# A two-stage feature-interaction kernel on eight cores: order of spreads, shape of folds, earlier sums and copies, first products by blocks

**Trace summary.** One profiled execution on the slowest core, in us unless ns is written; L12 is line 12 of the kernel. 1 busy time (PEld: TensorE's weight loads), 2 busy tenths in 40 slices (PEclk: granted clock), 3 DMA queues, 4 the chain that ended last, 5 costly groups with the idle time before them and its releaser, 6 DMA issues.

```text
span 248.0 us, 2478 instructions; the slowest of 8 cores (242.9 to 248.0 us)
## 1 busy us (share of the span) xinstructions
PE 219.2 (88%) x840; PEld 139.8 (56%) x840; DVE 202.4 (82%) x203; ACT 110.6 (45%) x146; POOL 185.5 (75%) x108
## 2 busy tenths in 40 slices
PE   4995699748999699399999999897989999998995
PEld 1693244214545355256775776575657777775664
DVE  4459685989787997659999978999998799999721
ACT  2710481201311452546257843824586368437402
POOL 4736874860747736999998997994999969949920
PEclk9999999997999999989999999999999999999999
DMA  5993000500496075001830480085007503700000
GB/s 92 245 324 111 3 9 5 83 13 1 130 171 173 8 169 123 0 0 44 179 65 0 125 155 9 0 191 95 0 0 191 98 0 34 138 0 0 0 0 0
DMA packets 11207, 18.50 MB, mean 75 GB/s; under 512 B 2680, under 2 KB 4610, under 8 KB 10940
## 3 DMA queue, kind: packets, MB, share of 16 engines
q1 hardware_dynamic: 9468, 17.91, 31.4%
q0 software_dynamic: 1728, 0.45, 2.1%
HBM read 6.17 MB, written 0.00 MB: 25 GB/s over the span
## 4 chain that ended last, share of the span: by engine, by line
PE 30%; DVE 26%; POOL 11%; issue 10%; DMA 8%; SPq 8%; another core or an unknown queue 3%; ACT 3%; DVEq 0%; ACTq 0%; POOLq 0%
PE cur L883 21%; DVE zz L659 15%; DMA vv<-s0h 5%; POOL emb L379 5%; POOL pl L389 4%; SPq L350 4%; DVE spread L667 3%; PE spread L810 3%; SPq L357 3%; POOL rest L394 2%; DMA emb<-in_tbl,ids_s 1%; DVE dl L673 1%; PE spread L854 1%; DMA wt<-in_sel_hi 1%
## 5 line engine op out<-in xcount | busy, mean ns | idle before, releaser
L389 POOL TENSOR_TENSOR pl<-zz,ph 128x1536 fp32r<-128x1536 f32 (+3 forms) x42 | 125.2, 3014 | 12.4 <-ACT ph L498 12.4
L659 DVE TENSOR_TENSOR zz<-spread,vv 128x1536 f32<-128x1536 f32 (+1 forms) x40 | 72.6, 1814 | 11.2 <-PE spread L854 4.9
L379 POOL DMA_INDIRECT emb<-in_tbl,ids_s x54 | 53.0, 982 | 36.6 <-issue 13.1
L498 ACT ACTIVATE ph<-zz 128x1536 fp32r<-128x1536 f32 (+3 forms) x42 | 54.2, 1293 | 55.4 <-DVE zz L659 48.8
L883 PE MATMUL cur<-ph,w1h 128*128 128x512 f32 x93 | 39.5, 424 | 5.3 <-POOL pl L389 5.3
L883 PE MATMUL cur<-pl,w1h 128*128 128x512 f32 x93 | 37.1, 399 | 0.0
L883 PE MATMUL cur<-ph,w1l 128*128 128x512 f32 x93 | 36.9, 397 | 0.0
L505 ACT ACTIVATE dh<-spread 128x512 fp32r<-128x512 f32 (+1 forms) x42 | 24.8, 590 | 22.2 <-DVE spread L667 15.9
L883 PE MATMUL cur<-zz,w1s 128*128 128x512 f32 x64 | 31.5, 616 | 1.9 <-issue 1.9
L883 PE MATMUL cur<-zz,w 117*128 117x512 f32 x70 | 33.0, 599 | 0.2 <-issue 0.2
L659 DVE TENSOR_TENSOR zz<-spread,aa 117x1536 f32<-117x1536 f32 (+2 forms) x16 | 28.5, 1784 | 3.1 <-issue 1.6
(11 more groups left out here) (114 smaller groups left out, 253.4 us busy)
## 6 DMA issues: line engine op xcount, KB each, us to landing
vv<-s0h SPq DMA_DIRECT2D x30, 256.0 KB
aa<-aa SPq DMA_DIRECT2D x18, 234.0 KB
w1s<-in_w SPq DMA_DIRECT2D x1, 1280.0 KB
wt<-in_wts SPq DMA_DIRECT2D x1, 1024.0 KB
vv<-in_small SPq DMA_DIRECT2D x4, 240.0 KB
emb<-in_tbl,ids_s POOLq DMA_INDIRECT x54
aa<-in_small SPq DMA_DIRECT2D x2, 240.0 KB
w<-in_w0a SPq DMA_DIRECT2D x1, 448.0 KB
```

The costliest lines, as they stand in the source:

```text
L379: nc.gpsimd.indirect_dma_start(emb[:, t, f, :], None, tables[f], bass.IndirectOffsetOnAxis(ap=ids_s[:, t, f:f + 1], axis=0),).then_inc(row ...
L389: nc.gpsimd.tensor_tensor(pl[0:rows, p, 0:n, :], zz[0:rows, u % ZRING, 0:n, :], ph[0:rows, p, 0:n, :].bitcast(f32), ALU.subtract).then_inc ...
L498: nc.scalar.activation(ph[0:rows, p, 0:n, :], zz[0:rows, u % ZRING, 0:n, :], ACT.Copy).then_inc(high_p, 1)
L659: nc.vector.tensor_tensor(zz[0:rows, u % ZRING, 0:n, :], one, other, ALU.mult).then_inc(zz_made, 1)
```

**Timings so far.**

| | us |
|---|---|
| median of 3 runs | 251.51 (250.09 to 255.82) |
| profiled execution, slowest core | 249.7 |
| span of its slowest core (core 5) | 248.0 |
| spans of the other cores | 242.9 to 246.9 |
| TensorE matmul busy | 219.2 (88%) |
| VectorE busy | 202.4 (82%) |
| GpSimd busy | 185.5 (75%) |
| ScalarE busy | 110.6 (45%) |

**Computes.**

```python
e = jnp.stack([tbl_f[ids[:, f]] for f in range(39)], axis=1)      # 2048 x 39 x 16
# two layers of products of all pairs, contracted with W0 and W1, per column d of the 16
z0 = jnp.einsum('bid,bjd->bdij', x0, x0).reshape(B, D, F0 * F0)
cur0 = jax.nn.relu(jnp.einsum('bdk,kl->bld', z0, W0))             # 128 outputs
next_h, direct0 = jnp.split(cur0, 2, axis=1)
z1 = jnp.einsum('bid,bjd->bdij', x0, next_h).reshape(B, D, F0 * Fk)
cur1 = jax.nn.relu(jnp.einsum('bdk,kl->bld', z1, W1))
result = jnp.concatenate([direct0, cur1], axis=1)
z = jnp.sum(result, axis=-1)                                      # sum over the 16 columns
# then a small network of three layers on [z, dense_ctx]
h = jnp.maximum(h @ W_top1 + b_top1, 0.0); h = jnp.maximum(h @ W_top2 + b_top2, 0.0)
y = h @ W_top3
```

**Change tried.**

- In a unit with `f` and `d` blocks (from unit 3 on, up to the fourth from the end), the spread of unit u+4 is put behind the fp32 terms of unit u, inside `contract`. In other units it stays ahead of them.
- `fold` becomes one `tensor_reduce` with a strided view, except for the very last one.
- `add_up1(c)` is put ahead of `product(u)` instead of behind `product_d(u)`. `rest_d` of unit 1 has no exception any more.
- `take_x` and `take_a` are at SLOT+2 and SLOT+3 in every slot.
- At the start, the spread of unit 0 goes ahead of the shifts; VectorE copies one shifted block of chunk 0 and ScalarE two; the products of units 0 and 1 are made in three and two instructions, and the contraction waits for each by a new semaphore `blocks_made`. `copy_a(1)`, the shifts of chunk 1 and the spread of unit 2 are put between the contractions of units 0 and 1, and three matmuls that kept TensorE busy are left out.
- Ways: unit 4 has four `f`. Units 14 and 15 become `fffd` (from `ppfd` and `pppd`), unit 17 `pfff` (from `ppff`), unit 20 `ppfd` (from `pppd`).
- The split of W0 into `w0l` on VectorE is at unit 7, not 5.
- The gates (8, 3), (11, 3) become (8, 2), (11, 2), and (13, 2) is added.

```diff
     [(["fff", "ffff"], None)]
-    + [(["fff", "ffff"], ["fffd"] * T1)]
-    + [(["ffd", "fffd"], ["fffd", "fffd", "fffd", "ppfd", "pppd"])]
-    + [(["pff", "ppff"], ["pppd", "pppf", "pppd", "pppf", "pppd"])]
+    + [(["fff", "ffff"], ["ffff"] + ["fffd"] * (T1 - 1))]
+    + [(["ffd", "fffd"], ["fffd"] * T1)]
+    + [(["pff", "pfff"], ["pppd", "pppf", "ppfd", "pppf", "pppd"])]
...
-W0_AT, W1_AT = FIRST_O[0] + 1, FIRST_O[0]
+W0_AT, W1_AT = FIRST_O[0] + 3, FIRST_O[0]
...
-GATES = [(0, 9), (2, 5), (4, 3), (5, 3), (6, 3), (7, 2), (8, 3), (9, 3), (10, 2), (11, 3), (12, 3)]
+GATES = [(0, 9), (2, 5), (4, 3), (5, 3), (6, 3), (7, 2), (8, 2), (9, 3), (10, 2), (11, 2), (12, 3), (13, 2)]
...
+def late_spread(u):
+
+    return B0 < u < U - AHEAD and "f" in UNITS[u][3] and "d" in UNITS[u][3]
...
-        SHIFT_BANKS = [[cur0, cur1, spread[2]], [cur1, copied_x, spread[3]]]
+        SHIFT_BANKS = [[cur1, spread[2], spread[3]], [cur1, copied_x, spread[3]]]
+        BY_VECTOR = [1, 2]
...
-                        if u == SLOT[c] + (AHEAD - 1 if c else 2):
+                        if u == SLOT[c] + 2:
                             take_x(c + 2)
-                        if u == SLOT[c] + (AHEAD if c else 3):
+                        if u == SLOT[c] + 3:
                             take_a(c + 2)
...
+                    if u == 0:
+
+                        for v in range(2):
+                            if v:
+                                dve.wait_ge(shift_by_act, v)
+                            nc.vector.tensor_tensor(zz[0:rows, 0, v, :], spread[0][0:rows, :], aa[0:rows, v, :],
+                                                    ALU.mult).then_inc(blocks_made, 1)
...
+                    if (t, rows) != (TILES - 1, L):
+                        nc.vector.tensor_reduce(feat[0:rows, t * TILE:(t + 1) * TILE],
+                                                sums[0:rows, :].rearrange("p (d b) -> p b d", b=TILE),
+                                                AX.X, ALU.add).then_inc(done, 1)
+                        return
...
+                    for c in range(CHUNKS - 1):
+                        if u == LAST_O[c] + 1 + AHEAD:
+                            add_up1(c)
                     product(u)
-                    if u and u - 1 != LAST_B[0]:
+                    if u:
                         rest_d(u - 1)
                     product_d(u)
...
                     for n, (w, x, ready) in enumerate(terms):
+                        if n == ways.count("f") and late_spread(u):
+                            make_spread(u + AHEAD)
...
+                pe.wait_ge(copies_taken, 1)
+                make_spread(0)
+                shift(0)
                 copy_a(0)
-                shift(0)
-                for u in range(B0):
-                    make_spread(u)
+                make_spread(1)
                 copy_x(1)
...
                 for u in range(U):
+                    if u == LAST_B[0]:
+                        copy_a(1)
+
+                        pe.wait_ge(shift_by_dve, BY_VECTOR[0])
+                        pe.wait_ge(shift_by_act, SHIFTED - BY_VECTOR[0])
+                        shift(1)
+                        make_spread(B0)
...
-                    elif B0 < u < U - AHEAD:
+                    elif B0 < u < U - AHEAD and not late_spread(u):
                         make_spread(u + AHEAD)
```

More of the change, by code:

```diff
@@ L466, in take_a, with take_shift @@
                     nc.scalar.activation(aa[0:ROWSA, V0 - 1, :], copied_a[0:ROWSA, :], ACT.Copy).then_inc(copies_taken, 1)
-                def take_shift(c):
-                    act.wait_ge(shift_made, SHIFTED * (c + 1))
-                    nc.scalar.activation(aa[0:ROWS0, SHIFTED - 1, :], SHIFT_BANKS[c][-1][0:ROWS0, :], ACT.Copy).then_inc(shift_by_act, 1)
+                def take_shift(c, v):
+                    act.wait_ge(shift_made, SHIFTED * c + v + 1)
+                    nc.scalar.activation(aa[0:ROWS0, v, :], SHIFT_BANKS[c][v][0:ROWS0, :], ACT.Copy).then_inc(shift_by_act, 1)
                 def make_h(c):
@@ L546, in _ @@
                 take_x(0)
+                for v in range(BY_VECTOR[0], SHIFTED):
+                    take_shift(0, v)
                 take_a(0)
-                take_shift(0)
                 take_x(1)
@@ L625, in take_shifts @@
                         dve.wait_ge(zz_made, LAST_B[c - 1] + 1)
-                    for v, bank in enumerate(SHIFT_BANKS[c][:-1]):
+                    for v, bank in enumerate(SHIFT_BANKS[c][:BY_VECTOR[c]]):
                         dve.wait_ge(shift_made, SHIFTED * c + v + 1)
@@ L643, in product @@
                         else:
-                            dve.wait_ge(shift_by_dve, (SHIFTED - 1) * (c + 1))
-                            dve.wait_ge(shift_by_act, c + 1)
-                        dve.wait_ge(copies_taken, 2 * c + 2)
+                            dve.wait_ge(shift_by_dve, sum(BY_VECTOR[:c + 1]))
+                            if u:
+                                dve.wait_ge(shift_by_act, SHIFTED * (c + 1) - sum(BY_VECTOR[:c + 1]))
+                        if u:
+                            dve.wait_ge(copies_taken, 2 * c + 2)
                     else:
@@ L656, in product @@
                         dve.wait_ge(groups_done, u - ZRING + 1)
+                    if u == 0:
[4 more added lines that the diff above has]
+                                                    ALU.mult).then_inc(blocks_made, 1)
+                        dve.wait_ge(shift_by_act, 2)
+                        nc.vector.tensor_tensor(zz[0:rows, 0, 2, :], spread[0][0:rows, :], aa[0:rows, 2, :],
+                                                ALU.mult).then_inc(zz_made, 1)
+                        return
+                    if u == 1:
+                        two = spread[1][0:rows, :].unsqueeze(1).to_broadcast([rows, 2, CHUNK])
+                        nc.vector.tensor_tensor(zz[0:rows, 1, 0:2, :], two, aa[0:rows, 0:2, :], ALU.mult).then_inc(blocks_made, 1)
+                        nc.vector.tensor_tensor(zz[0:rows, 1, 2:4, :], two, aa[0:rows, 2:4, :], ALU.mult).then_inc(zz_made, 1)
+                        return
                     one = spread[u % AHEAD][0:rows, :].unsqueeze(1).to_broadcast([rows, n, CHUNK])
@@ L769, in _ @@
                             add_up0(c)
-                    for c in range(CHUNKS - 1):
-                        if u == LAST_O[c] + 1 + AHEAD:
-                            add_up1(c)
                     if u == LAST_B[Q - 1] + 1 + AHEAD:
@@ L780, in _ @@
                 add_up1(CHUNKS - 1)
-                fold(1, sum1, feat1, L, sums1_made, 4, feat1_made)
+                fold(1, sum1, feat1, L, sums1_made, 1, feat1_made)
                 for m in range(1, M1 // 128, 2):
@@ L819, in copy_x @@
                     if c == 2:
-                        pe.wait_ge(shift_by_dve, 2 * (SHIFTED - 1))
+                        pe.wait_ge(shift_by_dve, sum(BY_VECTOR))
                     for d in range(DQ):
@@ L869, in contract @@
                         if ways[v] == "f":
-                            terms.append((w, zz[:, u % ZRING, v, :], (zz_made, u + 1)))
+                            made = (zz_made, u + 1)
+                            if u < B0 and v < 2:
+                                made = (blocks_made, 3 if u else v + 1)
+                            terms.append((w, zz[:, u % ZRING, v, :], made))
                             continue
```

17 lines of the change are left out of this document (6 added, 11 removed).

**Estimate beforehand.** TensorE's order was taken as the path, interrupted by waits, with GpSimd close behind. The terms summed to 17.6 us, taking the profiled 249.7 to 232.1; the forecast was placed at 233.0 us, range 228 to 241.

**After the run.** The kernel now needs 6.6% less time.

| | before | after |
|---|---|---|
| median, us | 253.15 (250.09 to 255.86, 10 runs) | 236.95 (234.44 to 239.76, 10 runs) |
| ratio | | 0.934, 95% interval 0.928 to 0.941 |
| profiled execution, us | 249.7 | 236.79 |
| span of its slowest core | 248.0 (core 5) | 235.2 (core 7) |
| median of the eight spans | 245.4 | 227.8 |

The account below looks back on a forecast made before the run.

Parts of the forecast that it names:

- The start, 6.0 us: Up to unit 5: block products, fp32 unit 4 and W0's later split save 6.0 us (bounds 4.5 and 7.9).
- 1.7 us for the earlier start: First product: VectorE copies and multiplies one block instead of three, so TensorE may start 1.7 us sooner.
- Sum at unit 11, 2.3 us: Before unit 11: `add_up1(0)` ahead of the product lets unit 11 follow unit 10 directly, saving 2.3 us.
- Ways of units 11 to 16, 4.9 us: Units 14 and 15 as `fffd` avoid waiting for `pl`; the stretch falls from 22.79 to 17.9 us, saving 4.9.
- 0.8 us to spare, no cost: Unit 16's first `p` term: gathered rows and splits were to be ready 0.8 us before TensorE needs them.
- rival 1: At unit 16: a late gate signal makes TensorE wait 2.5 us and the clock fall; result 237, chance 0.18.
- Two more conversions, +0.3 us: Units 17 and 20: their changed ways were to cost 0.3 us together.
- Sums in the slots, 0.85, 0.7 and 0.95: Three later slots, waits like unit 25's: the sooner sum saves 0.85, 0.7 and 0.95 us.
- Folds, 2.0 and 1.3 us, the first 0: Three folds cut from 5.4 to 1.0 us: first hidden, second saves 2.0 (units 35, 36), third 1.3.
- Late spread, 0: Units with `f` and `d`: spread behind fp32 terms counted as nothing, at worst 2.6 us once per such unit.
- The copies a step sooner, +1.1 us: `take_x` and `take_a` in five slots: 0.2 us reserved each, a 1.1 us cost; earlier DMA gain counted hidden.
- Last stretch, 1.3 us: Last five units: the shorter third fold cuts 16.71 us to 15.4, saving 1.3 us.

Follow-up runs that it names:

- e4: The changed kernel with `add_up1` put behind `product_d` again, so the sum comes later; 239.35 us (one run).
- e5: The changed kernel with units 14 and 15 as `ppfd` and `pppd` again; 241.86 us (one run).
- e6: The changed kernel with the last gates sooner, so the last two gathers go one unit earlier; 235.63 us (one run).
- e11: The kernel before with the short folds alone; 246.01 us (one run) against 253.15 for the kernel before.
- e1: The changed kernel with all four folds in two instructions again; 247.27 us (two runs).
- e2: The changed kernel with every spread of unit u+4 ahead of the contraction of unit u again; 236.88 us (two runs).
- e7: The changed kernel with `take_x` and `take_a` at SLOT+3 and SLOT+4 again; three runs of 240.05, 240.82 and 258.29 us.
- e10: The changed kernel with the gates of e6 and unit 51 as `ppfd` instead of `pppd`; 241.75 us (6 runs).
- e12: The changed kernel with the products of units 0 and 1 in one instruction each; 236.55 us (one run).

**Why the prediction was right, and where it missed.**

- **The start, 6.0 us: right by its mean, rough on the slowest core.** Medians gave 6.8 (6.35 for the median core), core 5 5.2. The 1.7 us for the earlier start (1.6 on core 5) and the 1.1 us of moved matmuls are both there: 0 to 1 grew from 2.68 to 3.73. What I missed is its spread. I kept one late signal of 2 us as a cost on core 5. On core 7 it cost 5.2 us (1 to 5 is 22.4 against 17.2 undelayed), of which 3.4 is the clock that fell behind it; core 5, late by as much and at full clock, took 19.7. Before, the same late signal was there (core 7 copied `h` 2.1 us after contraction 1) and did not show: its stretch 1 to 5 took 23.0 us, and those of cores 0 to 3, which had none, 22.4 to 23.6. As I read it, the wait for `dl` covered it. This widening is why the slowest core fell by 12.8 us and the median core by 17.6; it is of the size by which the likeliest value was too low.
- **Sum at unit 11, 2.3 us: right in size**, 2.3 by the medians, `e4` gives the same. Its net was less, as 0.8 went into the next gap.
- **Ways of units 11 to 16, 4.9 us: mechanism and size right, the gates missed.** `e5` puts the ways at 5.9; `e6` puts the stretch at 17.87 to 17.94. The ledger's 2.2 by medians is less than core 5's 3.3 because the term was read on core 5, whose stretch of 22.79 us was 1.4 above the median of 21.37. The failed step is "0.8 us to spare, no cost". The rows came 6.8 us after unit 12's end on core 0 (79.6 to 86.38), where I estimated 5.1; and the first to need them is `copy_x(4)`, 1.6 us ahead of the `p` term at which I looked (101.07 to 102.68 on core 7). This was rival 1 in place, but smaller (1.4 us in place of 2.5, no fall of the clock, no late signal needed).
- **Two more conversions, +0.3 us:** -0.2 by medians, +0.4 on core 5. Too small to judge.
- **Sums in the slots, 0.85, 0.7 and 0.95:** the ledger shows 0.8, 1.1 beside the fold's 2.0, and 1.4; `e4` gives 0.65, 0.2 and 0.55. Each is a share of a slot that several edits shorten.
- **Folds, 2.0 and 1.3 us, the first 0: right for the kernel before** (`e11`: 2.0, 1.25, 0.2) **and wrong for the changed one** (`e1`: 4.5, 0.55, 3.3). "The first is hidden" failed: what hid it was VectorE's lead, and the change itself takes 2.6 to 3.3 us of that lead away, about half of it by the earlier `take_a`. The prediction named that wait and what is queued behind it (`ph`, `dh`, `rest_d`), but priced it for `ph` alone and never set it against the fold that comes next on VectorE. The instruction itself took 1.06 to 1.10 us (forecast 1.03), in place of 2.87 + 3.48. The Trainium skill (SBUF — State Buffer, "Who interferes with whom") says that a reduction does not contend with GpSimd's reads; the trace agrees, with 1.10 us beside running subtractions.
- **Late spread, 0: missed by 1.3 us**, a gain (`e2`). I had priced only the delay of the later product, not the wait for `dl` that it takes away from ahead of the fp32 terms of units 5 and 6 (0.33 us ahead of unit 5 on core 4, and with the copy and the spread around it 0.75 in all).
- **The copies a step sooner, +1.1 us: wrong in sign by about 5 us** (`e7`: -4). I called the earlier DMA chain hidden behind VectorE's lead. As I read the waits of `e7`, there is no such lead once the stalls are out: `copy_a` waits for the copy, and what hangs on it by the DMAs comes late in turn (VectorE's waits for `vv` are 3.3 us between 120 and 166 us, against 2.4 in `e6`). The size is measured, this path is an argument.
- **Last stretch, 1.3 us: 0.55.** The 15.4 that I named is what the fold alone gives in the kernel before (`e11`, 15.43). In the changed kernel it gives 16.13. Either of two edits brings the rest back: the sum at its old place (`e4`, 15.32) or one unit's way (`e10`, 15.43). So 0.8 us of this term went into the sum that now comes sooner.

The sum came out near -17 because the errors cancelled, which is luck: too much for the ways (gates) and the last fold, too little for the spread, the folds as they act in the changed kernel, and the copies. Undone alone in the changed kernel, six edits are worth 8.3 (folds) + 5.9 (ways) + 4.3 (copies) + 3.4 (blocks) + 2.0 (sums) + 1.3 (spread) = 25.2 us; the change as a whole brought 17.2 by the ledger's medians. So the prices overlap. One part of that can be named: a fall of the clock is inside three of them (1.7 us in `e12`, up to 3.4 on a core in `e1` and in `e5`). The split of W0 and the ways of units 17 and 20 were not undone by themselves.

**What to carry to other kernels.**

When a change makes several edits at once, price each a second time with the others in place: work that is "hidden" is hidden by some engine's lead, and another edit may use that lead up (first fold 0 before, 3.3 us after) or need it (copies +1.1 forecast, 4 us gained). Find the first reader of a late input, not the reader that the old trace shows waiting: here it was `copy_x(4)`, 1.6 us ahead of the `p` term. And where the metric is the slowest of eight cores, sum the terms over the cores' median and put the spread of the cores on top as a term of its own.
